# Maxima of two units per instruction, sums in sets of 256 columns, and a new division of the statistics and normalisations among VectorE, ScalarE and GpSimd

### What does this kernel compute?

```python
def xattn(q, k, v):          # q (16,128,256), k = v = ctx_512 (16,128,64), D = 8
    qh = q.reshape(b, s, KVH, G, D).transpose(0, 2, 3, 1, 4)
    kh = k.reshape(b, s, KVH, D).transpose(0, 2, 1, 3)
    vh = v.reshape(b, s, KVH, D).transpose(0, 2, 1, 3)
    attn = softmax(einsum('bkgsd,bktd->bkgst', qh, kh) / sqrt(D))
    return einsum('bkgst,bktd->bkgsd', attn, vh).transpose(0, 3, 1, 2, 4).reshape(b, s, 256)

def ffn(x, up_weight, down_weight, up_scale, down_scale, output_scale):
    hidden = relu(einsum('bsd,hd->bsh', x, sign(up_weight)) * up_scale)
    return einsum('bsh,dh->bsd', hidden, sign(down_weight)) * down_scale * output_scale

x = x + tanh(g_xattn[0]) * xattn(layernorm(x), ctx_512, ctx_512)
x = x + tanh(g_ffn[0]) * ffn(layernorm(x), ...)
```

### Which lines change?

- A maxima instruction covers two units, 128x1024 in and 128x8 out, so that there are 64 in place of 128; the scores of a unit pair wait for the maxima of the pair before it in the same tile.
- The weighted sums of four units are made in two sets of 256 columns, at two neighbouring unit places (c = 2, 3 and c = 5, 6), where one set of 512 stood at c = 3 and c = 5.
- Head: the split of the keys of batches 4 to 15 goes from VectorE to ScalarE (high and middle part) and GpSimd (rest and low part); ScalarE copies out both key banks; the queries of batch 2 are made by ScalarE; the memsets of VA come earlier; the statistics of batches 4 to 11 are made by ScalarE by two activations with accumulation for each batch; those of the last group come later.
- Second layer norm: its application goes from GpSimd to ScalarE, and the splits of groups 1 to 3 go from GpSimd to VectorE. Group 0 is applied at t = 10 to 12 and split at t = 12.
- End: the residual additions of the output go from GpSimd to VectorE, the sign transposes (UT, DT) are issued at t = 13 and 14, seven feed-forward units stand in steps 14 and 15, and the eighth at the start of step 16.

```diff
--- before.py
+++ after.py
...
         def max_of(u):
-            return u + 1
+            return u // 2 + 1
...
             for t in range(-1, B + 1):
-                if t == -1:
-                    stacked(2, 0)
-                    stacked(2, 1)
                 if has(t, 0):
                     shifts(t, 1)
                     if has(t, 3):
                         stacked(t + 3, 0)
+                if t == B - 3:
+                    up_signs(0)
+                    tokens(0, 0)
                 if t == B - 2:
-                    tokens(0, 1)
+                    up_signs(1)
+                    down_signs(0)
                 if has(t, 1):
                     shifts(t + 1, 0)
-                if t >= 0 and has(t, 3):
+                if t == -1:
+                    stacked(2, 0)
+                    stacked(2, 1)
+                elif has(t, 3):
                     stacked(t + 3, 1)
-                if -1 <= t <= 4:
-                    keys(t + 3)
-                if t in (8, 9):
-                    up_signs(t - 8)
-                if t in (12, 13):
-                    down_signs(t - 12)
                 if t == B - 3:
-                    tokens(0, 0)
+                    tokens(0, 1)
+                if t == B - 2:
+                    down_signs(1)
+                if 0 <= t <= 5:
+                    keys(t + 2)
             for p in range(2):
...
-            def apply_batches(n, i0, i1):
-                pool.wait_ge(rs2_ready, n + 1)
-                for i in range(i0, i1):
-                    b = n * GB + i
-                    last = nc.gpsimd.tensor_scalar(XN[:, i, :], X[:, b, :], MV2[:, b, 0:1], RS2[:, b:b + 1],
-                                                   ALU.subtract, ALU.mult)
-                last.then_inc(xn_ready, 1)
...
             def low_group(n):
                 pool.wait_ge(xh_ready, n + 1)
-                if n:
-                    pool.wait_ge(xt_ld[1], 16 * n)
                 nc.gpsimd.tensor_tensor(XH[:, 1, :, :], XN[:, :, :], XH[:, 0, :, :], ALU.subtract).then_inc(xl_ready, 1)
...
+            def rest_of_keys():
+                ks = KROWS[1]
+                pool.wait_ge(kb_hi, 1)
+                nc.gpsimd.tensor_tensor(KR[:, ks, :], CTX[:, :, :].rearrange("p b (j d) -> p (b j) d", d=D)[:, ks, :],
+                                        KP[:, ks, 0, 0:D], ALU.subtract).then_inc(kb_r1, 1)
+            def low_keys():
+                ks = KROWS[1]
+                pool.wait_ge(kb_mid, 1)
+                nc.gpsimd.tensor_tensor(KP[:, ks, 0, 2 * D:3 * D], KR[:, ks, :], KP[:, ks, 0, D:2 * D],
+                                        ALU.subtract).then_inc(kb_lo, 1)
...
+            nc.gpsimd.memset(va[1][:, :, :, 0:16], 0.0).then_inc(v_ready, 1)
+            rest_of_keys()
             inverse_roots(1)
+            nc.gpsimd.memset(va[1][:, :, :, 17 + D:32], 0.0).then_inc(v_ready, 1)
+            low_keys()
             pool.wait_ge(hi_ready, halves_of(1))
             low_queries(1, slice(0, QH))
-            layer_norm(2, 1)
-            high_queries(2)
-            pool.wait_ge(hi_ready, halves_of(2))
...
+                if t == -1:
+                    pool.wait_ge(hi_ready, halves_of(2))
+                    low_queries(2, slice(0, QH))
+                    shift_halves(0, 1)
                 if has(t, 4):
                     layer_norm(t + 4, 1 if t + 4 < GB else (t + 4) // GB + 1)
...
-                if t == B - 6:
+                if t in (3, 7):
+                    inverse_roots(3 + t // 7)
+                if t == B - 7:
                     root_group(0)
                 if t == B - 4:
-                    apply_batches(0, 0, 2)
-                    apply_batches(0, 2, 4)
                     high_group(0)
-                if t == B - 3:
                     low_group(0)
                 if t == B - 2:
                     root_group(1)
-                    apply_batches(1, 0, 2)
-                    apply_batches(1, 2, 4)
-                if t == B - 1:
-                    high_group(1)
-                    low_group(1)
             add_attention(B - 1)
-            for n in range(NG - 1):
-                if n < NG - 2:
-                    root_group(n + 2)
-                    apply_batches(n + 2, 0, 2)
-                    apply_batches(n + 2, 2, 4)
-                    high_group(n + 2)
-                    low_group(n + 2)
-                for h in range(2):
-                    add_outputs(n, h)
+            root_group(2)
+            root_group(3)
...
+            def high_keys():
+                act.wait_ge(ld_ctx[1], 16)
+                nc.scalar.copy(KP[:, KROWS[1], 0, 0:D],
+                               CTX[:, :, :].rearrange("p b (j d) -> p (b j) d", d=D)[:, KROWS[1], :]).then_inc(kb_hi, 1)
+            def statistics(b):
+                act.wait_ge(ld_x[b // GB + 1], 16)
+                if b > GB:
+                    act.wait_ge(var_ready, b - GB)
+                nc.scalar.activation(JK[:, :], X[:, b, :], ACT.Identity, scale=-1.0 / (16 * E),
+                                     accum_out=NA1[:, b:b + 1]).then_inc(mean_ready, 1)
+                act.wait_ge(mean_ready, b - GB + 1)
+                nc.scalar.activation(JK[:, :], X[:, b, :], ACT.Square, scale=1.0 / 16, bias=NA1[:, b:b + 1],
+                                     accum_out=VR1[:, b:b + 1]).then_inc(var_ready, 1)
+            def apply_batch(n, i):
+                act.wait_ge(nb2_ready, n + 1)
+                if n:
+                    act.wait_ge(xl_ready, n)
+                b = n * GB + i
+                nc.scalar.activation(XN[:, i, :], X[:, b, :], ACT.Identity, bias=NB2[:, b:b + 1],
+                                     scale=RS2[:, b:b + 1]).then_inc(xn_ready, 1)
...
+            keys_out(0)
+            high_keys()
             act.wait_ge(qtr_done, 2)
             nc.scalar.copy(QT[0][:, 2:4, :].rearrange("p a n -> p (a n)"),
                            QBANK[1][:, 0:1024]).then_inc(qt_ready[1], 1)
             middle()
-            keys_out(1)
             layer_norm(1, 1)
             high_queries(1, slice(0, QH))
-            for t in range(-2, B + 1):
+            keys_out(1)
+            layer_norm(2, 1)
+            high_queries(2, slice(0, QH))
+            stacked_out(1)
+            for b in range(GB, 2 * GB):
+                statistics(b)
+            values()
+            for t in range(B + 1):
                 for c in range(NC):
                     if has(t, 0):
...
-                    if c == 1 and t == -1:
-                        stacked_out(1)
                     if c == 3 and has(t, -1):
                         act.wait_ge(pv_done, 2 * t)
                         nc.scalar.copy(OS[(t - 1) % 2][:, :], PO[:, :]).then_inc(os_ready, 1)
-                    if t == -2 and c == 6:
-                        stacked_out(0)
-                        values()
-                    if 3 <= t <= 10 and c == 5:
-                        sign((t - 3) // 4, (t - 3) % 4)
-                    if (t, c) in ((B - 2, 2), (B - 2, 5), (B - 2, 7), (B - 1, 1), (B - 1, 4), (B - 1, 7)):
-                        first_hidden({2: 0, 5: 1, 7: 2}[c] if t == B - 2 else {1: 3, 4: 4, 7: 5}[c])
+                    if t in (0, 1) and c in (2, 6):
+                        statistics(2 * GB + 2 * t + c // 6)
+                    if 2 <= t <= 5 and c == 5:
+                        sign(0, t - 2)
+                    if (t, c) in ((6, 5), (7, 5), (B - 3, 5), (B - 2, 1)):
+                        sign(1, {6: 0, 7: 1, B - 3: 2, B - 2: 3}[t])
+                    if (t, c) in ((10, 5), (11, 1), (11, 5), (12, 1)):
+                        apply_batch(0, {(10, 5): 0, (11, 1): 1, (11, 5): 2, (12, 1): 3}[(t, c)])
+                    if (t, c) in ((B - 2, 2), (B - 2, 4), (B - 2, 6), (B - 1, 0), (B - 1, 2), (B - 1, 4)):
+                        first_hidden((t - B + 2) * 3 + (c // 2 - 1 if t == B - 2 else c // 2))
+                    if t == B - 1 and c in (1, 3, 5, 7):
+                        apply_batch(1, c // 2)
+                    if t == B - 1 and c == 6:
+                        hidden(0, 6)
                     if t == B and c == 1:
-                        hidden(0, 6)
-            hidden(0, 7)
+                        hidden(0, 7)
             for n in range(1, NG):
                 for k in range(HK):
                     hidden(n, k)
+                    if n < NG - 1 and k < 2:
+                        apply_batch(n + 1, 2 * k)
+                        apply_batch(n + 1, 2 * k + 1)
...
+            def variances(n):
+                dve.wait_ge(var_ready, (n - 1) * GB)
+                nc.vector.tensor_scalar(VE1[:, STAT[n]], VR1[:, STAT[n]], EPS, None, ALU.add).then_inc(ve_ready, 1)
...
+            def high_group(n):
+                dve.wait_ge(xn_ready, GB * n + GB)
+                dve.wait_ge(xt_ld[0], 16 * n)
+                nc.vector.tensor_copy(XH[:, 0, :, :], XN[:, :, :]).then_inc(xh_ready, 1)
+            def low_group(n):
```

(228 more changed lines are left out.)

54 lines of the change are left out of this document (11 added, 43 removed).

### What did one profiled run look like?

The page is one execution under the profiler, slowest core; times in us unless marked ns, Lnnn a source line. Parts: engine busy times, 40 slices in busy tenths (PEclk is TensorE's granted clock), DMA queues, the critical chain, the costliest instruction groups (busy, mean ns, idle before and its releaser), DMA issues.

```text
span 205.6 us, 4182 instructions
## 1 busy us (share of the span) xinstructions
PE 166.5 (81%) x1441; PEld 93.0 (45%) x1441; DVE 164.9 (80%) x343; ACT 129.8 (63%) x227; POOL 144.3 (70%) x238
## 2 busy tenths in 40 slices
PE   5556669898879989868799573999998969989990
PEld 5445344344434454424344331244455636656660
DVE  6989997899999999989999672575868494695644
ACT  2473345777788888968477660766556745767750
POOL 3618998977999899896875981359339999980500
PEclk9995855999999999999999995799999999999997
DMA  4995537768486758694274444000500062061303
GB/s 110 254 355 226 107 77 134 83 131 155 79 154 111 84 104 103 116 130 80 54 107 81 80 79 77 2 3 5 102 0 3 0 128 76 3 153 51 102 3 102
DMA packets 59060, 19.54 MB, mean 95 GB/s; under 512 B 53536, under 2 KB 58784, under 8 KB 59040
## 3 DMA queue, kind: packets, MB, share of 16 engines
q1 hardware_dynamic: 57280, 19.01, 45.4%
q10 hardware_dynamic: 1760, 0.27, 0.8%
HBM read 4.86 MB, written 2.10 MB: 34 GB/s over the span
## 4 chain that ended last, share of the span: by engine, by line
PE 39%; DVE 30%; POOL 9%; issue 7%; DMA 6%; ACT 5%; SPq 3%; ACTq 0%; POOLq 0%; DVEq 0%
DVE NM L722 13%; PE PO L907 8%; PE PSA L952 7%; PE PT L969 5%; PE PT L894 5%; PE PSB L969 5%; DVE HP L692 3%; DMA QT<-MT 3%; POOL XN L375 2%; ACT P L569 2%; PE PO L952 2%; DVE ST L631 2%; PE PX L915 2%; PE PX L952 2%; DMA XT<-XH 2%
## 5 line engine op out<-in xcount | busy, mean ns | idle before, releaser
L569 ACT ACTIVATE P<-PT 128x512 f32<-128x512 f32 x128 | 70.2, 596 | 36.1 <-PE PT L894 34.8
L894 PE MATMUL PT<-QT,KTA 64*128 64x512 f16 x128 | 44.1, 404 | 8.1 <-ACT P L569 5.2
L692 DVE TENSOR_TENSOR HP<-HF,HP 128x512 f16<-128x512 f32 x32 | 32.6, 1032 | 13.8 <-ACT HP L546 13.6
L722 DVE TENSOR_REDUCE NM<-PSA 128x4 f32<-128x512 f32 x64 | 43.0, 672 | 0.0
L722 DVE TENSOR_REDUCE NM<-PSB 128x4 f32<-128x512 f32 x64 | 40.9, 670 | 0.6 <-PE PSB L880 0.6
L907 PE MATMUL PO<-P,VA 128*32 128x512 f32 x256 | 35.8, 632 | 1.2 <-ACT OS L575 1.1
L311 POOL TENSOR_TENSOR QS<-Q,QS 128x768 f16<-128x768 f32 (+1 forms) x17 | 27.4, 1617 | 2.4 <-ACT QS L513 2.3
L894 PEld LDWEIGHTS PT<-QT,KTA 64*128 64x128 bf16 x128 | 11.9, 95 | 36.9 <-ACT P L569 18.1
L880 PE MATMUL PSA<-KTA,QT 64*128 64x128 bf16 x256 | 25.7, 229 | 3.3 <-DVE NM L722 3.3
L880 PE MATMUL PSB<-KTA,QT 64*128 64x128 bf16 x256 | 26.1, 229 | 1.8 <-DVE NM L722 1.6
L952 PE MATMUL PSA<-XT,UT 128*128 128x512 f16 x80 | 21.4, 392 | 3.2 <-issue 3.2
(11 more groups left out here) (97 smaller groups left out, 259.1 us busy)
## 6 DMA issues: line engine op xcount, KB each, us to landing
out<-X SPq DMA_DIRECT2D x8, 256.0 KB, 2.1
X<-in_x SPq DMA_DIRECT2D x3, 512.0 KB, 10.6
UW<-in_L_ffn_up_weight SPq DMA_DIRECT2D x1, 1024.0 KB, 10.2
DW<-in_L_ffn_down_weight SPq DMA_DIRECT2D x1, 1024.0 KB, 9.8
QT<-MT SPq DMA_DIRECT2D x32, 8.0 KB
QT<-QS SPq DMA_TRANSPOSE x28, 3.1
CTX<-in_ctx SPq DMA_DIRECT2D x1, 384.0 KB, 6.0
X<-in_x SPq DMA_DIRECT2D x1, 384.0 KB, 7.0
```

Source lines behind the costliest of these rows:

```text
L569: nc.scalar.activation(P[t % 2][:, c, :], PT_[c % 2][:, :], ACT.Exp, scale=SCALE).then_inc(exp_done, 1)
L692: nc.vector.tensor_tensor(HP[g % 4][:, 1, :], HF[g % 2][:, :], HP[g % 4][:, 0, :], ALU.subtract).then_inc(hl_ready, 1)
L722: nc.vector.tensor_reduce(NM[b % 2][:, c // 4, c % 2, c // 2 % 2, :], PSU[u % 4].rearrange("p (g t) -> p g t", g=G), AX.X, ALU.max, negate ...
L894: nc.tensor.matmul(PT_[c % 2][:, :], KTA[rows, b, c // 2 * 128:c // 2 * 128 + 128], QT[b % 4][rows, c // 2, :], start=True, stop=True).the ...
```

### What were the times without the change?

| | |
|---|---|
| time, median of 3 (lowest to highest) | 208.37 us (208.18 to 209.15) |
| the profiled execution's own time | 207.34 us |
| its span | 205.6 us |
| mean granted TensorE clock | 0.935 |
| busy: TensorE matmul / VectorE / ScalarE / GpSimd | 166.5 / 164.9 / 129.8 / 144.3 us |
| VectorE, row maxima (128 instructions) | 83.9 us |
| ScalarE, exponentials (128 instructions) | 70.2 us |
| VectorE, statistics of one batch (mean of 16) | 0.411 us |
| GpSimd, applying the second layer norm (16 instructions) | 22.2 us |

### Did it help?

Slower: a run takes 4.6% more time than it did.

The kernel after takes 216.72 us (median of 4 runs, 215.11 to 218.63) against 208.76 us before: a ratio of 1.046 with a 95% interval of 1.038 to 1.054 (the two medians alone give 1.038). It is slower, by about 8 us by the medians and 9.5 us by the ratio, where about 10 us less were forecast. Ratios and intervals rest on the fast runs alone, those at most 1.5% above the fastest one of the same kernel, and where their median differs from that of all runs it follows as the fast median (216.5 us for the kernel after, whose profiled execution is its one slow run). The profiled execution took 218.63 us, 2 us above the median, with a span of 216.8 us and a mean granted clock of 0.893 (before: 205.6 us and 0.935).

The account below looks back on a forecast made before the run. VectorE was taken as the limit in steady attention and head, with GpSimd's XN and a transpose in the chain before the feed-forward block. Sum: 208.4 - 3 - 3 - 4 - 3 + 3 = 198.4 us, range 192.5 to 205.

Parts of the forecast that it names:

- friction: Loop: score banks freed in pairs make TensorE and VectorE hand over less smoothly, divided sums cost weight loads; 3 us lost.
- the slower way that the prediction named: Loop: each of 64 pairs leaves VectorE waiting 0.3 us for scores, 19 us in all, about 214 us; chance of slower 0.07.
- VectorE as the limit of the loop, pairs worth 3 us: Steady attention: VectorE limits; 64 fewer maxima instructions free about 4 us of it, 3 us reach the end.
- Sums in two sets, counted as friction: Loop: weighted sums in two sets cost more weight loads, counted with the paired bank freeing as 3 us lost.
- The head, 3 us: Head: VectorE limits; more than 6 us of work leaves it, nearly full GpSimd takes some over, so 3 us gained.
- The application of the second layer norm, 4 us: Ahead of the feed-forward block: application moves from GpSimd to ScalarE, between exponentials two steps earlier; 4 us gained, transpose not counted.
- GpSimd's hold on VectorE in the feed-forward block, 3 us: Feed-forward block: VectorE's low part takes 2.62 us while GpSimd works on XN; without GpSimd that goes, 3 us gained.

### Why was the prediction wrong?

The prediction put the change at 198.4 us, a gain of 13 us in four terms less 3 us of friction. The kernel takes 216.7 us, 8 us more than before. It lies near the 214 us of the slower way that the prediction named, by chance: that way is not what happened.

**Main cause.** In the loop over the batches VectorE waits twice, 2.5 and 2.8 us, for inverse roots that GpSimd now makes at the end of steps 3 and 7, behind a residual and the low parts of a batch's queries, while VectorE asks for them first thing in steps 4 and 8. All maxima stand behind that wait, TensorE runs out of banks and stands for 2.5 and 2.1 us, and it comes back at the 1.2 GHz level for some 6 us each time. The two steps, measured between ScalarE's copies of the batches' sums out of PSUM, last 11.0 and 10.7 us against 6.9 and 6.0 before. With the roots one step earlier, and nothing else changed, both waits were gone and the ratio to the kernel before was 1.007 (1.001 to 1.013) in place of 1.046: about 8 of the 9.5 us of that ratio come from there (by the medians 6.4 us, from 216.7 to 210.3). The kernel before with its roots moved as late took 210.75 us, 2.75 more; there TensorE paused 1.51 us behind the longer wait and the clock held.

**The step that failed.** The prediction added up durations that leave one engine or another, and took friction as an even charge on the pairs. It did not check, for the small instructions whose place moved, where the producer stands in its engine's order when the consumer asks. It put such waits at nothing. The diff shows them: roots behind the low parts in steps 3 and 7, and the offsets at (t, c) = (4, 0) and (8, 0). Before the change the roots stood ahead of the high parts of a step (steps 1 and 4), and VectorE waited 1.0 us for roots in the whole run.

**VectorE as the limit of the loop, pairs worth 3 us.** The size per instruction was right: a pair takes 1.13 to 1.14 us from start to start, against 1.20 for two single ones, so about 4 us of VectorE are saved. None of it can be seen at the end. Steps without a long wait went from 5.97 us to 6.25 to 6.7 us. In this kernel's order TensorE can't refill half a pair, and VectorE can't start on half of one; its wait for scores rose from 0.6 to 5.3 us. With the maxima single again in the kernel after, that wait was 0.8 us, the steps without a long wait still lasted 6.2 to 6.8 us, and the time was 214.7 us, a difference that is not clear of noise. The way to a slower kernel that the prediction named, VectorE waiting for scores at every pair (19 us), has the right place, but it is small: 5.3 us of waits in all.

**Sums in two sets, counted as friction.** That sign was wrong. TensorE does take longer for them, twice 0.64 us where one set of 512 columns takes 1.07, but beside paired maxima they help: with the earlier roots, sums put back to 512 columns took the ratio from 1.007 to 1.025, some 4 us. VectorE's wait for one of the two score tiles rose from 2.7 to 7.9 us, which fits that divided sums shorten the stretch in which TensorE fills no bank. Without the earlier roots the same edit gave 1.052 against 1.046, which is not clear of noise. With maxima and sums both as before, and the earlier roots, the ratio was 1.004 (1.001 to 1.007), so the two loop edits together neither gained nor lost anything that can be told from noise, where the prediction had 3 us of gain and 3 us of friction.

**The head, 3 us.** The work did leave VectorE, and the first exponential starts at 24.9 us instead of 27.1. But the first batch's sums leave PSUM at 37.6 us, as before (37.7). A batch's statistics cost ScalarE about 1.24 us (two activations and two accumulator reads), against 0.41 us on VectorE, and eight batches' worth stand ahead of and between the first exponentials; the chain that ended last runs through three of them, 1.1 us each, between 28.6 and 37.2 us. Ahead of them it runs through a DMA transpose of queries of 4.93 us. VectorE waits 3.7 us in two waits for these statistics; the longer one, 2.27 us, stands behind the first copy of sums, and the interval to the second copy is 2.2 us longer than before. TensorE's clock is at 0.50 from 20 to 32 us, but it was low before too (0.51 from 15 to 22 us and from 25 to 35 us). That ScalarE's statistics took the gain is read from the trace and was not tried by itself.

**The application of the second layer norm, 4 us.** The stall ahead of the first feed-forward unit did shrink, from 14.5 to 11.1 us between the 13th and the 14th copy of sums. The next two intervals, with feed-forward units in them, grew by 1.3 and 1.1 us, so that 1.0 us is left of the 4. As the prediction said, a transpose still ends that stall: the DMA of the second half of UT, 3.22 us, now in the place where one of XT stood.

**GpSimd's hold on VectorE in the feed-forward block, 3 us.** That the low part of the hidden units would get faster was right. The prediction laid its length to GpSimd's work on XN and didn't tell the parts of that work apart, and the application is not the one that counts: in the trace before, VectorE's low part keeps its 0.68 us while GpSimd applies the norm (XN), and takes 2.61 us while GpSimd subtracts for its low split (XH):

```profile
156.11 6.59 POOL L375 TENSOR_SCALAR XN<-X,MV,RS 128x256 f32<-128x256 f32 x4
159.39 0.68 DVE L692 TENSOR_TENSOR HP<-HF,HP 128x512 f16<-128x512 f32 x1
164.38 2.13 POOL L391 TENSOR_TENSOR XH<-XN,XH 128x1024 f16<-128x1024 f32 x1
164.45 2.61 DVE L692 TENSOR_TENSOR HP<-HF,HP 128x512 f16<-128x512 f32 x1 [1.04 <-ACT HP L546]
```

All nine low parts of over 1 us overlap that subtraction or GpSimd's residual additions of the output, and the change takes both away from GpSimd there, so the low part fell from 1032 to 690 ns on average, and the longest to 0.69 us. From unit 8's first relu to the end the block takes 50.7 us against 51.9, a gain of 1.2 us, because TensorE was busy most of that time anyway, and ScalarE now has the application between its relus. But that relu starts 5.2 us after the last copy of sums, not 3.1: VectorE makes four batches' statistics (1.4 us) ahead of a division for which TensorE waits 2.4 us. So the end is 0.8 us longer.

### What carries over to other kernels?

Where engines run in order, a small instruction that moves is a large risk: for every wait in the new order ask what stands ahead of its producer at that moment, and place it a step ahead if its inputs allow. Price a stall on the engine that feeds TensorE by what TensorE does afterwards too, as a VectorE wait of 2.5 us lengthened a step by 4 us here where the clock fell, and one of 2.4 us in the kernel before with late roots, where the clock held, by 1.6 us. Coarser instructions and coarser hand-overs are one edit: take the saving only with the piece sizes of the other engine matched to it.

### What did the runs show of the hardware that was not expected?

- A TensorE wait of 2.51 us was followed by about 6 us at a granted clock of 0.50; in another kernel with nearly the same wait on VectorE (2.41 us), TensorE's pause was 1.51 us and the clock stayed at 1.00. With single maxima in the kernel after it stayed at 1.00 behind a pause of 1.57 us and fell for some 3 us behind one of 1.70 us. The Trainium skill, "TensorE: Matmul & The Clock Gate", section "HAM oscillation — how this bites in real kernels", tells of a kernel that falls back to the throttled level at each of its DMA waits; the first of these traces shows the same behind a wait on another engine.
- A ScalarE activation with an accumulator appears as two instructions, the activation (0.42 or 0.51 us for 128x256) and a read of the accumulator (0.19 us).
- In the kernel before, VectorE's tensor_tensor of 128x512 with both inputs in SBUF lasted 0.69 us alone, and 1.38 to 2.61 us while GpSimd ran a tensor_tensor on 128x1024 or 128x512 of other tiles. While GpSimd ran tensor_scalar it was GpSimd that got slower, from 1.22 us to as much as 1.96 us for 128x256, and VectorE's instruction stayed at 0.68 to 0.72 us (0.90 once).
